# Edge network of a graph kernel: the bucket scatter carries finished 128-column rows, and the per-edge gather goes

## The chip, the cores and the metric

The kernel runs on one core of a Trainium2 chip. The metric is the time of one execution on the device, in microseconds. Before the change it is 15,833.88 us, the median of three runs (15,800.53 to 15,834.84).

## The reference, cut to what matters

Four graph layers stand one after the other, each on the layer norm of the running state and added back to it. There are 12,500 nodes with 128 features and 212,500 edges. The change concerns the second layer and the end of the first.

```python
# end of layer 0
return jax.nn.log_softmax(out, axis=-1)          # out = aggregated rows + b2
...
x = x + _L0_gnn_ref(h, edge_index, ...)
h = jnp.maximum(_layernorm(x, axis=-1), 0.0)
# layer 1: edge network and node network; row, col = src, dst
edge_input = jnp.concatenate([x[row], x[col], edge_attr], axis=-1)   # 128 + 128 + 16
h = jax.nn.silu(edge_input @ eW1 + eb1)
m_ij = jax.nn.silu(h @ eW2 + eb2)
agg = jax.ops.segment_sum(m_ij, row, num_segments=x.shape[0])
update = jax.nn.silu(jnp.concatenate([x, agg], axis=-1) @ nW1 + nb1) @ nW2 + nb2
return x + update
```

The edges come sorted by `dst`. The edge network has to sum its messages by `src`.

## The kernel before, in words

All five engines run programs written by hand, block after block; a block ends when all engines have reached its end. Inside a block the order on each engine is the order of the code, and semaphores are the only ties. The stages in order: sorting help and projections; two attention layers (`attention`), which gather one 512-byte row per edge by indirect DMAs of GpSimd (POOL), 128 edges each; a short block that prepares buckets; the **scatter stage**; the **edge stage**; the node network; the graph convolutions of layers 2 and 3 (`aggregate`), again gathers of POOL.

Edges stand in K = 1664 tiles of 128, of which 1661 hold edges. Source nodes are split into buckets of `BW` = 112 neighbouring nodes, and the scatter stage sorts the edges by bucket: every edge gets a slot in `rec_d`, where each bucket begins at a multiple of 128, so that each of `KT` = 1776 tiles of 128 slots has sources of one bucket.

**Scatter stage** (`for n in range(RB)`, RB = 208 steps of `HALF` = 8 tiles). DVE compares the source buckets with a row of numbers (`pick`, L1832); PE adds these one-hot masks into running counts in two PSUM banks (L1954, L1958); DVE picks each edge's slot out of the counts (`select`, L1842, L1844) and turns it into a whole number (`number`, L1853). ACT loads 16 edge attributes per edge (L1819) and packs destination number and place in the bucket beside them (L1821, L1822): 18 columns (`RW`). POOL then issues eight indirect DMAs, one a tile, from SBUF to `rec_d` (L1971). The record buffers form a ring of four. PE walks through a step in this order: both matmuls L1954, then both L1958, each of which waits for DVE. `side(*beside(n))` puts other work between the steps on PE, DVE, ACT and SP: the log-softmax of layer 0 (steps 0 to 55), layer norm statistics, then for each of 14 groups of 7 node tiles the transposed normed rows, two projections (`tab_b` = source half, `tab` = destination half), the node network's part, and last clearing the sums `F`.

**Edge stage** (NQ = 444 steps of `RQ` = 4 tiles of slots). SP brings the records (L2032) and for every tile one window of 112 rows of `tab_b` (L2035), `LR` = 8 steps ahead at most. POOL gathers the destination rows of `tab`, one indirect DMA a tile (L2049). PE does, in this order within a step, the transposed gathered rows and the window times the transposed one-hot (L2108, L2109), transposes of the one-hots of a later step (L2117), the second layer (L2123) and the sums by source (L2131) of earlier steps. DVE adds a bias (L2072), adds the sums into `F` at the bucket's columns (L2082) and makes one-hots (L2091). ACT copies the transposed one-hots (L2143) and applies Silu twice (L2147, L2150).

Of the kernel before, what the change touches and what calls it, by code (L numbers as in the profile page):

```python
# [29 lines left out]
P = 128  # L30
# [25 lines left out]
BW = 112  # L56
NB = NP // BW
RW = 18
RQ = 4
KT = 1776  # L60
# [4 lines left out]
FILL = 48  # L65
# [17 lines left out]
def build(nc, t, out, stop=99):  # L83
    ctx = ExitStack()
    with ctx:
# [23 lines left out]
        dstT_d = dram("dstT_d", (P, K), I32)  # L109
# [91 lines left out]
        idx_taken = sig("idx_taken")  # L201
        order_in = sig("order_in")
# [30 lines left out]
        dstT = fslot(5).bitcast(I32)  # L233
# [559 lines left out]
        def attention(heads, table, ald_table, ex, whole_rows, next_columns=None, fills=None):  # L793
# [90 lines left out]
            FILLS = KT // FILL  # L884
# [4 lines left out]
            with nc.Block() as block:  # L889
# [40 lines left out]
                def _(sp):  # L930
                    for n in range(NBT):
# [13 lines left out]
                        if fills is not None and 1 <= n <= FILLS:  # L945
                            sp.dma_start(fills[1].rearrange("(p m j) w -> p m (j w)", p=P, m=FILLS)[:, n - 1], empty).then_inc(late_zero.sem, 16)
# [38 lines left out]
                def _(v):  # L985
# [3 lines left out]
                    if fills is not None:  # L989
                        v.memset(blank, 0.0)  # L990
                        linker(v)(v.memset(empty, 0.0))
                        v.memset(empty.rearrange("p (j w) -> p j w", w=RW)[:, :, RW - 1:RW], -1.0).then_inc(dve_a.sem, 1)
# [3 lines left out]
                    linker(v)(v.memset(F[:, :], 0.0))  # L996
# [334 lines left out]
        FIRST_COUNTS, ON_ACT = 28, 76  # L1331
# [11 lines left out]
        with nc.Block() as block:  # L1343
# [18 lines left out]
            def _(sp):  # L1362
# [26 lines left out]
                sp.dma_start(dstT_d, dstT).then_inc(tables_zero.sem, 16)  # L1389
# [50 lines left out]
            def _(v):  # L1440
# [103 lines left out]
                for g in range(G):  # L1544
# [4 lines left out]
                    v.tensor_copy(dstT[:, g * P:(g + 1) * P], PS[:, b * 1024 + 512 + P:b * 1024 + 512 + 2 * P])  # L1549
# [21 lines left out]
            def _(pe):  # L1571
# [29 lines left out]
                for g in range(G):  # L1601
# [4 lines left out]
                    pe.transpose(PS[:, b * 1024 + 512 + P:b * 1024 + 512 + 2 * P], dstF[:, g * P:(g + 1) * P], ident[:, :])  # L1606
# [17 lines left out]
        if stop <= 2: return  # L1624
# [4 lines left out]
                                 (bias_b[0], row(t["L0_gnn_b2"]).broadcast_to([P, D]))],  # L1629
# [4 lines left out]
        attention(1, tab_g2, ald_rows1, ex1, whole_rows[1])  # L1634
# [11 lines left out]
        dst_col, src_bucket, src_loc, tmp_i = in_hs(K, I32), in_hs(K), in_hs(K), in_hs(K, I32)  # L1646
        before_chain = [in_hs(P) for _ in range(HALF)]
        ones = in_hs(P)
        tot, full, upto, begin, tally, spare = (in_hs(NB) for _ in range(6))
        full_i = in_hs(NB, I32)  # L1650
        rec = [in_hs(HALF * RW) for _ in range(4)]
        W4B = QUAD * NB
        picked_b = [in_hs(HALF * NB // 2, BF16) for _ in range(2)]
        chosen = [in_hs(W4B) for _ in range(2)]
        slot_f = in_hs(HALF)
        chains = [bank(g, W4B) for g in range(2)]
        iota_r = bank(7, NB)
        slot_i = [in_hs(HALF, I32) for _ in range(4)]
        above_m, upto_m = in_hs(P // 2, BF16), in_hs(P // 2, BF16)
        base_f, base_i, pm8, p_i = in_hs(NT_B), in_hs(NT_B, I32), in_hs(1), in_hs(2, I32)  # L1660
        with nc.Block() as block:
            @block.sync
            def _(sp):
                sp.dma_start(dst_col, dstT_d).then_inc(loads.sem, 16)
                sp.wait_ge(dve_c.sem, dve_c.after(1))
                sp.dma_start(base_d.rearrange("(c p) -> p c", p=P), base_i).then_inc(loads.sem, 16)
                sp.wait_ge(loads.sem, loads.after(32))
# [17 lines left out]
            def _(v):  # L1685
# [24 lines left out]
                link(v.tensor_scalar(base_i, base_f, float(BW), None, ALU.mult))  # L1710
                v.nop().then_inc(dve_c.sem, 1)

                y = src_loc
                link(v.tensor_scalar(y, srcT[:, 0:K], 0.5, 1.0 / BW, ALU.add, ALU.mult))
                link(v.tensor_copy(tmp_i, y))
                link(v.tensor_copy(src_bucket, tmp_i))
                link(v.scalar_tensor_tensor(src_loc, src_bucket, float(-BW), srcT[:, 0:K], ALU.mult, ALU.add))
                over = tmp_i.bitcast(F32)
                link(v.tensor_scalar(over, src_loc, 0.0, None, ALU.is_lt))
                link(v.tensor_tensor(src_bucket, src_bucket, over, ALU.subtract))  # L1720
                link(v.scalar_tensor_tensor(src_loc, over, float(BW), src_loc, ALU.mult, ALU.add))
                v.wait_ge(pe_b.sem, pe_b.after(1))
        loads.passed(32); pe_a.passed(1); pe_b.passed(1); dve_a.passed(1); dve_b.passed(1); dve_c.passed(1)

        attr_by_row = attr_d.rearrange("(p g c) d -> g c p d", g=G, c=P)
        rows_used = lambda n: min(HALF, (E - n * HALF // P * P + ROW - 1) // ROW - n * HALF % P)
        sent = lambda r, m: 16 * sum(rows_used(n) for n in range(r, 4 * m, 4))
        in_rec = lambda r: rec[r].rearrange("c (j w) -> c j w", w=RW)
        SOFT, NORM = 4, 4
        TURN = 8  # L1730
        NORM_AT = SOFT * NG
        TURN_AT = NORM_AT + NORM
        CLEAR_AT = TURN_AT + TURN * NG
        CLEAR = 8
        in_group = lambda a, q: a[:, q * GW:(q + 1) * GW]
        shared = [in_group(wk, b) for b in range(2)]
        ex_, turned_h, out_b, out_a = (in_group(wk, n) for n in range(2, 6))
        logits, made_b = PS[:, 1024:1024 + GW], PS[:, 2048:2048 + GW]
        mx, nmx, ssum, lns, lse = (sm[:, NT + n * GRP:NT + (n + 1) * GRP] for n in range(5))
        eb1 = W[4]  # L1740

        def beside(n):

            if n < NORM_AT:
                return "soft", n // SOFT, n % SOFT
            if n < TURN_AT:
                return "norm", 0, n - NORM_AT
            if n < CLEAR_AT:
                return "turn", (n - TURN_AT) // TURN, (n - TURN_AT) % TURN
            return "clear", 0, n - CLEAR_AT  # L1750

        with nc.Block() as block:
            @block.sync
            def _(sp):
                def bring(q):
                    sp.wait_ge(pe_a.sem, pe_a.after(q - 1))
                    sp.dma_start(group(shared[q % 2]), rows_of(whole_rows[1], q)).then_inc(more_in[q % 2].sem, 16)

                bring(0)
                for dst, src in ((W[0], t["L1_gnn_eW1"][0:D, :]), (W[1], t["L1_gnn_eW1"][D:2 * D, :]), (W[2], t["L1_gnn_eW2"]),  # L1760
                                 (W[3], t["L1_gnn_nW1"][0:D, :]), (bcol[:, 0:1], colv(t["L1_gnn_nb1"])),
                                 (eb1, row(t["L1_gnn_eb1"]).broadcast_to([P, D])),
                                 (bias_b[1], row(t["L1_gnn_eb2"]).broadcast_to([P, D])), (locT[:, :], loc_d)):
                    sp.dma_start(dst, src).then_inc(loads.sem, 16)
                sp.dma_start(ebi[0:1, :].rearrange("a (q g) -> a q g", g=G), eb_i_d.rearrange("(a g) q -> a q g", a=1))\
                    .then_inc(order_in.sem, 16)
                for q in range(1, NG):
                    bring(q)
                sp.wait_ge(pe_a.sem, pe_a.after(NG))
                sp.dma_start(bias_b[0][0:1, :], row(t["L1_gnn_nb2"])).then_inc(loads.sem, 16)  # L1770
                for q in range(NG):

                    sp.wait_ge(dve_c.sem, dve_c.after(q + 1))
# [9 lines left out]

            @block.scalar
            def _(act):
                link = linker(act, achain)

                def side(what, q, ph):
                    if what == "soft" and ph == 2:
# [806 lines left out]
```

## Time and profile before

| What | Value |
|---|---|
| median of three runs | 15,833.88 us |
| profiled execution: its time, and its span | 15,796.9 us both |
| bucket block, 4872.7 to 4900.5 us | 27.8 us |
| scatter stage, 4900.5 to 7020.4 us | 2119.9 us |
| edge stage, 7020.4 to 9299.3 us | 2278.9 us |
| POOL busy over the span | 11,420.8 us (72%) |
| PE busy over the span | 7551.0 us (48%) |

The profiled execution is 37 us (0.23%) below the median and within the spread of the runs. Shares of the whole span are means over stages with different limits, so the stages are read one by one. Times inside the span count from its start.

### The profile page before, as it was taken

How to read it: one execution, taken by the hardware profiler on the slowest of the kernel's cores; microseconds unless marked ns; L12 is line 12 of the kernel's file. 1: busy time of each engine (PE TensorE's matmuls, PEld its weight loads, DVE VectorE, ACT ScalarE, POOL GpSimd, SP SyncE). 2: the span in 40 equal slices, each digit the busy share in tenths (PEclk: the TensorE clock that was granted, in tenths of full speed). 3: DMA queues.
4: the chain of work that ended last, by engine and by line, in shares of the span. 5: the costliest groups of instructions: out<-in, count | busy, mean ns of one | idle time of the engine just before them, and what ended most of it. 6: DMA issues, size and time to landing. Idle time of an engine off the chain costs nothing. (4 is left out here: it accounts for less than half of the span.)

```text
span 15796.9 us, 167737 instructions
## 1 busy us (share of the span) xinstructions
PE 7551.0 (48%) x37264; PEld 5970.0 (38%) x37264; DVE 6568.2 (42%) x14422; ACT 1622.5 (10%) x4027; POOL 11420.8 (72%) x12019
## 2 busy tenths in 40 slices
PE   2333333333334344327777765555555555455555
PEld 2322232322222122117777753333343333334444
DVE  5555553555555433435555542222232222422222
ACT  4000000000001100003333320000000000100000
POOL 6777775777775777777777757777767777477776
PEclk5666666666655555559999975555555555555555
DMA  4333322222221111124444452222222222122222
GB/s 135 78 74 74 70 62 64 54 54 54 54 54 37 20 31 31 28 36 107 107 107 107 107 86 54 55 55 69 52 62 54 54 54 55 50 54 54 54 54 64
DMA packets 1273684, 998.10 MB, mean 63 GB/s; under 512 B 709963, under 2 KB 1095368, under 8 KB 1270878
## 3 DMA queue, kind: packets, MB, share of 16 engines
q0 software_dynamic: 384320, 685.84, 18.9%
q1 hardware_dynamic: 657222, 276.88, 6.8%
q10 hardware_dynamic: 231160, 24.66, 1.1%
q8 instruction: 327, 5.36, 0.1%
q14 instruction: 655, 5.37, 0.1%
HBM read 867.49 MB, written 132.36 MB: 63 GB/s over the span
## 5 line engine op out<-in xcount | busy, mean ns | idle before, releaser
L714 POOL DMA_INDIRECT wk<-tab,srcT x4903 | 4626.0, 943 | 1672.9 <-issue 1493.6
L744 PE MATMUL PS<-wk 128*128 128x128 f32 x9870 | 2534.3, 438 | 2840.9 <-DMA wk<-tab,srcT 2840.8
L827 POOL DMA_INDIRECT hs<-tab_g,srcT x3322 | 3145.9, 947 | 1019.5 <-issue 1003.0
L744 PEld LDWEIGHTS PS<-wk 128*128 128x128 f32 x9870 | 2173.6, 324 | 3455.5 <-DMA wk<-tab,srcT 3450.0
L777 DVE TENSOR_TENSOR F<-F,PS 128x512 f32 x1248 | 859.4, 689 | 4514.0 <-PE PS L744 4495.5
L2049 POOL DMA_INDIRECT wk<-tab,hs x1776 | 1677.6, 945 | 578.3 <-issue 539.3
L1971 POOL DMA_INDIRECT rec_d<-hs x1661 | 1608.5, 968 | 540.8 <-issue 505.2
L981 PE MATMUL PS<-wk,hs 128*128 128x128 f32 x6656 | 1272.2, 370 | 681.2 <-DVE hs L1014 652.1
L981 PEld LDWEIGHTS PS<-wk,hs 128*128 128x128 f32 x6656 | 1185.2, 276 | 769.9 <-issue 717.0
L1029 DVE TENSOR_TENSOR F<-F,PS 128x126 f32 x3328 | 950.5, 286 | 662.4 <-ACT hs L916 188.6
L1958 PE MATMUL PS<-hs 128*128 128x448 bf16 x416 | 224.6, 540 | 1281.3 <-DVE hs L1842 1281.3
L729 PE MATMUL PS<-wk 1*128 1x512 bf16 x1248 | 741.3, 594 | 130.2 <-DVE wk L653 130.1
L2108 PE MATMUL PS<-ident,wk 128*128 128x128 f32 x1776 | 503.8, 284 | 569.1 <-DMA wk<-tab,hs 563.2
L653 DVE TENSOR_TENSOR wk<-PS,locT 128x1024 f32<-128x1024 f32 x624 | 759.1, 1217 | 0.1
L965 PE MATMUL PS<-ident,wk 128*128 128x128 f32 (+1 forms) x104 | 45.1, 434 | 1408.7 <-ACT wk L906 1408.7
L2072 DVE TENSOR_TENSOR hs<-PS,wts 128x512 f32<-128x512 f32 x444 | 306.9, 691 | 935.6 <-PE PS L2131 891.8
L2109 PE MATMUL PS<-wk,hs 128*128 128x128 f32 x3552 | 630.4, 280 | 0.0
L1958 PEld LDWEIGHTS PS<-hs 128*128 128x128 bf16 x416 | 43.0, 103 | 1526.5 <-DVE hs L1842 1526.5
L2109 PEld LDWEIGHTS PS<-wk,hs 128*128 128x128 f32 x3552 | 561.1, 199 | 0.0
L965 PEld LDWEIGHTS PS<-ident,wk 128*128 128x128 f32 (+1 forms) x104 | 14.8, 142 | 1435.8 <-ACT wk L906 1435.8
L2082 DVE TENSOR_TENSOR F<-F,PS 128x112 f32 x1776 | 476.5, 268 | 183.4 <-DVE F L2082 8.3
L1014 DVE TENSOR_TENSOR hs<-hs,PS 128x1024 f32<-128x1024 f32 x416 | 496.2, 1213 | 66.7 <-PE PS L970 66.7
(424 smaller groups left out, 9874.7 us busy)
## 6 DMA issues: line engine op xcount, KB each, us to landing
hs<-tab_b SPq DMA_DIRECT2D x1776, 56.0 KB
st<-tab SPq DMA_DIRECT2D x6144, 0.5 KB
wk<-tab,srcT POOLq DMA_INDIRECT x4903
wk<-tab ACTq DMA_DIRECT2D x4096, 0.5 KB
hs<-tab_g,srcT POOLq DMA_INDIRECT x3322
wk<-tab,hs POOLq DMA_INDIRECT x1776
rec_d<-hs POOLq DMA_INDIRECT x1661, 2.1
rec_d<-wk SPq DMA_DIRECT2D x37, 432.0 KB
```

What stands on the lines that cost most here:

```text
L653: return v.tensor_tensor(dst, iota_ps[:, 0:w].unsqueeze(1).broadcast_to([P, HALF, w]), loc.unsqueeze(2).broadcast_to([P, HALF, w]), ALU.is ...
L714: pool.indirect_dma_start(gbuf[g % 4 * QUAD + u], None, table, bass.IndirectOffsetOnAxis(srcT[:, edges_of(k)], 0))\
L729: pe.matmul(bank(g % NBK), zeros[:, 0:P], zeros, start=True, stop=False, skip_group_check=True)
L744: last = pe.matmul(to, rows[u], onehot[j], start=False, stop=u == tiles_of(g) - 1, skip_group_check=True)
L777: v.tensor_tensor(cols, cols, bank(g % NBK), ALU.add).then_inc(added.sem, 1)
L827: pool.indirect_dma_start(gt[n % 2][:, j, :], None, table, bass.IndirectOffsetOnAxis(srcT[:, n * BT + j:n * BT + j + 1], 0)).then_inc(half ...
L981: last = pe.matmul(tile_of(in_bank(g), u), gt[s][:, j, 0:D], onehot[j % (2 * HALF)], start=True, stop=True)
L1029: v.tensor_tensor(cols, cols, in_bank(k // QUAD)[:, c + 1:c + P - 1], ALU.add).then_inc(added.sem, 1)
L1971: pool.indirect_dma_start(rec_d, bass.IndirectOffsetOnAxis(slot_i[r][:, j:j + 1], 0), tile_of(rec[r], j, RW), None).then_inc(scattered[r]. ...
L2049: pool.indirect_dma_start(tile_of(b_rows[s], u), None, tab, bass.IndirectOffsetOnAxis(comb[s].bitcast(I32)[:, c:c + 1], 0))\
L2108: pe.matmul(z, tile_of(b_rows[s], u), ident[:, :], is_transpose=True, start=True, stop=False)
L2109: last = pe.matmul(z, tile_of(a_win[s], u), tile_of(combT[d], u), start=False, stop=True)
```

## The change

Each edge's record becomes a finished row: the projection of its destination node plus the product of its 16 attributes with their part of the weight, 128 columns, with the place in the bucket behind it (132 columns, `RW = D + 4`). These rows are made in the scatter stage on PE. The edge stage reads them in slot order and gathers nothing. Buckets are 128 nodes wide (98 buckets instead of 112, 1764 tiles of slots, 441 steps). The log-softmax, the norm and the destination projection now run in a block of their own ahead of the scatter stage, since the rows need the projection; the other side work stays in the scatter stage. `rec_d` is filled with zeros in 42 DMAs of 2.8 MB beside the first attention (16 MB in all before, in 37 DMAs).

```diff
-BW = 112
+BW = P
-RW = 18
+RW = D + 4
-KT = 1776
+KT = 1764
@@ new block: softmax, norm and destination projection, nothing beside it
+                for q in range(NG):
+                    z = z_ps[q % 2]
+                    v.wait_ge(pe_a.sem, pe_a.after(q + 1))
+                    link(v.tensor_reduce(of_group(mx, q), group(z), AX_X, ALU.max))
+                    v.tensor_scalar(of_group(nmx, q), of_group(mx, q), -1.0, None, ALU.mult).then_inc(dve_b.sem, 1)
+                    v.tensor_tensor(in_group(xs, q), in_group(xs, q), z, ALU.add).then_inc(dve_a.sem, 1)
+                    v.wait_ge(dve_a.sem, dve_a.after(q + 1))
+                    stats_of(v, xs, q)
...
+                for q in range(NG):
+                    if q + 1 < NG and q + 1 in norm_on_dve:
+                        norm(q + 1)
+                    v.wait_ge(pe_c.sem, pe_c.after(q + 1))
+                    v.tensor_tensor(group(out_b[q % 2]), group(z_ps[1]), every(eb1), ALU.add).then_inc(dve_c.sem, 1)
@@ scatter stage, SP: what a step brings
+                    sp.dma_start(hotT[r], loc_rows_d.rearrange("g (m j) c -> (g m) (j c)", j=HALF)[n:n + 1, :].broadcast_to([P, HALF * P]))\
+                        .then_inc(loc_in[r].sem, 16)
+                    for j in range(HALF):
+                        sp.dma_start(tile_of(b_win[r], j), tab_b[bass.ds(first[j], P), :]).then_inc(wins_in[r].sem, 16)
@@ scatter stage, ACT
+                def turned_attr(n):
+                    act.wait_ge(attr_turned.sem, attr_turned.after(n + 1))
+                    act.copy(attrT[n % 2], attr_ps).then_inc(attrT_in.sem, 1)
...
+                    if n >= RING3:
+                        act.wait_ge(scattered[r].sem, scattered[r].after(sent(n)))
+                    act.copy(in_rec(r)[:, :, D], loc_g[n // CPG % 2][:, n % CPG * HALF:(n % CPG + 1) * HALF]).then_inc(loc_packed.sem, 1)
+                    for h in range(2):
+                        act.wait_ge(u_made.sem, u_made.after(2 * n + h + 1))
+                        act.copy(in_rec(r)[:, h * QUAD:(h + 1) * QUAD, 0:D], u_ps[h].rearrange("c (j f) -> c j f", f=D))\
+                            .then_inc(u_out.sem, 1)
@@ scatter stage, DVE: one more operation a step
+                def onehot_rows(n):
+                    v.wait_ge(loc_in[r].sem, loc_in[r].after((n // RING3 + 1) * 16))
+                    v.tensor_scalar(hotT[r], hotT[r], pcol[:, 0:1], None, ALU.is_equal).then_inc(hot_ready.sem, 1)
@@ scatter stage, PE: 32 matmuls in two halves, ahead of the counts
+                    if n > 0:
+                        pe.wait_ge(u_out.sem, u_out.after(2 * n - 1 + h))
+                    for u in range(QUAD):
+                        j = h * QUAD + u
+                        z = tile_of(u_ps[h], u)
+                        pe.matmul(z, tile_of(hotT[r], j), tile_of(b_win[r], j), start=True, stop=False)
+                        last = pe.matmul(z, attrT[n % 2], in_edge_w(j), start=False, stop=True)
+                    last.then_inc(u_made.sem, 1)
@@ scatter stage, POOL
-                    pool.wait_ge(packed.sem, packed.after(n * 2 + 2))
+                    pool.wait_ge(loc_packed.sem, loc_packed.after(n + 1))
+                    pool.wait_ge(u_out.sem, u_out.after(2 * n + 2))
@@ edge stage, SP and POOL
+                    sp.dma_start(in_rows(s), rec_d[n * (RQ * P):(n + 1) * (RQ * P), :].rearrange("(u e) w -> e u w", e=P))\
+                        .then_inc(row_in[s].sem, 16)
+                        sp.dma_start(tile_of(a_win[s], u), tab[bass.ds(first[u], P), :]).then_inc(win_in[s].sem, 16)
-                        pool.indirect_dma_start(tile_of(b_rows[s], u), None, tab,
-                                                bass.IndirectOffsetOnAxis(comb[s].bitcast(I32)[:, c:c + 1], 0))\
-                            .then_inc(got[s].sem, 16)
@@ edge stage, PE
-                        pe.wait_ge(got[s].sem, got[s].after((h + 1) * (16 * RQ)))
+                        pe.wait_ge(row_in[s].sem, row_in[s].after((h + 1) * 16))
-                            pe.matmul(z, tile_of(b_rows[s], u), ident[:, :], is_transpose=True, start=True, stop=False)
+                            pe.matmul(z, tile_of(u_rows[s], u, RW)[:, 0:D], ident[:, :], is_transpose=True, start=True, stop=False)
```

PE's order in the scatter stage, before: a step's counts (L1954, L1958, the masks in `hs`), then side work of the softmax (L1918 to L1920).

```order
L1954 MATMUL PS<-hs 128x448 x2
L1958 MATMUL PS<-hs 128x448 x2
L1918 MATMUL PS<-ident,F 128x128
L1919 MATMUL PS<-wk,ident 128x128
L1920 MATMUL PS<-wts,hs 128x128
```

The same place in the changed program: the end of a step's rows (L2110 the one-hot times the window, L2111 the attributes times their weight; the pair stands eight times in a step), the counts (L2092, L2096), a piece of side work (L2123) and the next step's start (L2085 turns its attributes).

```order
L2110 MATMUL PS<-F 128x128
L2111 MATMUL PS<-wk 128x128
L2092 MATMUL PS<-wk 128x392 x2
L2096 MATMUL PS<-wk 128x392 x2
L2123 MATMUL PS<-wts,F 128x128 x7
L2085 MATMUL PS<-ident,wk 128x128
```

The counts have moved behind the rows of their own step; ahead of them PE stood free.

DVE's order in a step of the scatter stage, before (mask, two halves of the selection, the whole number, then softmax side work):

```order
L1832 TENSOR_TENSOR hs<-PS,hs 128x896
L1842 TENSOR_TENSOR hs<-PS,hs 128x448
L1844 TENSOR_REDUCE hs<-hs 128x4
L1842 TENSOR_TENSOR hs<-PS,hs 128x448
L1844 TENSOR_REDUCE hs<-hs 128x4
L1853 CAST hs<-hs 128x8
L1858 TENSOR_REDUCE sm<-PS 128x7
```

And in the changed program, where the one-hot over 1024 columns (L2016) is new and both its operands lie in SBUF:

```order
L2016 TENSOR_SCALAR F<-F,pcol 128x1024
L2023 TENSOR_TENSOR wk<-PS,F 128x784
L2033 TENSOR_TENSOR wk<-PS,wk 128x392
L2035 TENSOR_REDUCE wk<-wk 128x4
L2033 TENSOR_TENSOR wk<-PS,wk 128x392
L2035 TENSOR_REDUCE wk<-wk 128x4
L2044 CAST wk<-wk 128x8
```

The chain from mask to number keeps its order and gets one operation ahead of it.

## Rows read from the trace of the kernel before

**Rows 1.** Busy tenths in 40 slices, from the page.

```profile
PE   2333333333334344327777765555555555455555
POOL 6777775777775777777777757777767777477776
```

**Rows 2.** Stretches: busy us by engine (instructions), granted clock, DMA share, GB/s.

```profile
4872.70:4900.50 27.80, 9.00 (x31) 5.67 (x31) 24.61 (x68) 0.91 (x6) 0.05 (x1) 0.62 0.31 66
4900.50:7020.40 2119.90, 791.90 (x2252) 401.19 (x2251) 838.31 (x1537) 198.03 (x775) 1608.44 (x1661) 0.53 0.17 26
7020.40:9299.30 2278.90, 1692.38 (x14208) 1626.98 (x14209) 1131.53 (x3997) 805.79 (x1333) 1677.62 (x1776) 0.98 0.48 105
```

**Rows 3.** Costliest groups, from the page: busy, mean ns | idle before, releaser.

```profile
L2049 POOL DMA_INDIRECT wk<-tab,hs x1776 | 1677.6, 945 | 578.3 <-issue 539.3
L1971 POOL DMA_INDIRECT rec_d<-hs x1661 | 1608.5, 968 | 540.8 <-issue 505.2
```

**Rows 4.** Timeline of one edge step: start, duration, what, [idle before].

```profile
8002.29 1.47 DVE L2082 TENSOR_TENSOR F<-F,PS 128x112 f32 x4
...
8002.74 0.30 PE L2108 MATMUL PS<-ident,wk 128*128 128x128 f32 x1 [1.17 <-DMA wk<-tab,hs]
...
8003.68 1.01 DVE L2091 TENSOR_SCALAR hs<-iota_row,hs 128x112 f32<-128x112 f32 x4
...
8004.43 0.97 PEld L2123 LDWEIGHTS PS<-wts,hs 128*128 128x128 f32 x8
...
8005.43 1.04 PE L2131 MATMUL PS<-hs 128*128 128x112 f32 x8
...
8005.69 0.60 ACT L2147 ACTIVATE hs<-PS 128x512 f32<-128x512 f32 x1 [0.37 <-PE PS L2123]
...
8006.58 0.69 DVE L2072 TENSOR_TENSOR hs<-PS,wts 128x512 f32<-128x512 f32 x1 [1.90 <-PE PS L2131]
...
8007.75 0.30 PE L2108 MATMUL PS<-ident,wk 128*128 128x128 f32 x1 [1.27 <-DMA wk<-tab,hs]
```

**Rows 5.** Timeline of SP at the edge stage's start, running free.

```profile
7028.73 0.38 SPq L2032 DMA_DIRECT2D hs<-rec_d  x1
...
7031.61 0.40 SPq L2032 DMA_DIRECT2D hs<-rec_d  x1
```

**Rows 6.** Timeline near the edge stage's end, weight loads at the lower clock.

```profile
9275.00 1.83 PEld L2123 LDWEIGHTS PS<-wts,hs 128*128 128x128 f32 x8
```

**Rows 7.** Timeline of one step's counts in the scatter stage.

```profile
5003.87 0.93 PE L1954 MATMUL PS<-hs 128*128 128x448 bf16 x2
...
5006.33 0.55 PE L1958 MATMUL PS<-hs 128*128 128x448 bf16 x1 [0.63 <-DVE hs L1842]
```

**Rows 8.** Groups by line, 4900 to 6700 us: busy, mean ns | idle before.

```profile
L403 ACT ACTIVATE F<-xs,nmr,rstd 128x128 f32<-128x128 f32 x98 | 39.2, 480 | 0.0
...
L1792 ACT ACTIVATE wk<-PS,sm 128x128 f32<-128x128 f32 x98 | 34.5, 374 | 22.7 <-DVE sm L1859 22.6
...
L373 DVE BATCH_NORM_STATS2 st<-xs 128x6 f32<-128x128 f32 x98 | 20.3, 278 | 0.5
...
L1858 DVE TENSOR_REDUCE sm<-PS 128x7 f32<-128x896 f32 x14 | 15.2, 1083 | 0.0
...
L1807 ACT COPY wk<-PS 128x896 f32<-128x896 f32 x14 | 12.6, 897 | 0.0
```

**Rows 9.** Timeline at the program's start: POOL's first gather beside two casts.

```profile
39.57 1.03 DVE L1468 CAST hs<-hs 128x1664 f32<-128x1664 int32 x1 [12.59 <-PEq L259]
...
40.28 1.61 POOL L1349 DMA_INDIRECT wk<-dst_d,hs  x1 [34.28 <-POOLq L259]
...
40.74 1.03 DVE L1470 CAST hs<-hs 128x1664 f32<-128x1664 int32 x1
```

**Rows 10.** DMA queues, from the page: packets, MB, share of 16 engines.

```profile
q0 software_dynamic: 384320, 685.84, 18.9%
q1 hardware_dynamic: 657222, 276.88, 6.8%
```

More of the change, by code:

```diff
@@ new lines, in _, with norm @@
+                v.nop().then_inc(h1_ready.sem, 1)
+                def norm(q):
+                    sg, dg = (group(in_group(a, q)) for a in (xs, hs))
+                    m3, r3 = (of_group(a, q).unsqueeze(2).broadcast_to([P, GRP, D]) for a in (mean, rstd))
+                    link(v.tensor_tensor(dg, sg, m3, ALU.subtract))
+                    v.wait_ge(normed_in.sem, normed_in.after(q))
+                    v.scalar_tensor_tensor(dg, dg, 0.0, r3, ALU.max, ALU.mult).then_inc(normed_in.sem, 1)
@@ L1949, in _, with turn_attr, slots @@
-                for n in range(RB):
+                def turn_attr(n):
+                    r = n % RING3
+                    pe.wait_ge(attr_in[r].sem, attr_in[r].after((n // RING3 + 1) * 16))
+                    pe.wait_ge(attrT_in.sem, attrT_in.after(n))
+                    pe.transpose(attr_ps, attr[r], ident[:, :]).then_inc(attr_turned.sem, 1)
+                def slots(n):
                     pe.wait_ge(onehot_ready.sem, onehot_ready.after(n + 1))
@@ L2005, in build @@
+        hot = [in_hs(RQ * P) for _ in range(LR)]
+        combT, h1, msg = ([wk[:, (2 * n + d) * RQ * P:(2 * n + d + 1) * RQ * P] for d in range(2)] for n in range(3))
+        bases = wk[0:1, 6 * RQ * P:6 * RQ * P + KT].bitcast(I32)
+        in_rows = lambda s: u_rows[s].rearrange("e (u w) -> e u w", w=RW)
         starts = ebi[0:1, :].rearrange("a (g u) -> a g u", u=QUAD)
+        at_base = lambda n, eng: nc.values_load_multi_w_load_instructions(
+            bases[0:1, bass.ds(n * RQ, RQ)], engines=[eng], min_val=0, max_val=NP - P,
+            skip_runtime_bounds_check_because="the table holds first nodes of buckets")[1]
@@ L2016, in _ @@
-            @block.vector
-            def _(v):
-                v.tensor_tensor(starts[:, :, 1:QUAD], starts[:, :, 1:QUAD],
-                                starts[:, :, 0:1].broadcast_to([1, K // QUAD, QUAD - 1]), ALU.subtract)
-        loads.passed(64)
-        at_base = lambda n, eng: nc.values_load_multi_w_load_instructions(
-            bases[0:1, bass.ds(n * RQ, RQ)], engines=[eng], min_val=0, max_val=NP,
-            skip_runtime_bounds_check_because="the table holds first nodes of buckets")[1]
@@ L2053, in _ @@
-                for n in range(NQ):
-                    gather(n, n % LR, n // LR)
+                pool.memset(F[:, :], 0.0).then_inc(edge_clear.sem, 1)
             def steps(eng, step):
```

595 lines of the change are left out of this document (339 added, 256 removed).

## The prediction

> **What bounds the kernel now.** I read the page first, then the stretches by stage, then the timeline of single steps. On the page, POOL is busy seven tenths in nearly every slice while PE mostly stands at two to five tenths [rows 1]. POOL is as busy as it can be there: an indirect DMA takes 945 to 968 ns of it, and behind each stand about 0.3 us that are put down to issue (505.2 us for 1661, so 0.30 us) [rows 3]. A scatter so costs (1608.5 + 505.2) / 1661 = 1.27 us, a gather (1677.6 + 539.3) / 1776 = 1.25 us. The scatter stage holds 1661 scatters: 1661 x 1.27 = 2114 us of its 2119.9 [rows 2, 3]. The edge stage holds 1776 gathers: 2217 us of its 2278.9, the rest being its start and end. Both stages run at POOL's pace.
>
> One step of the edge stage takes 8007.75 - 8002.74 = 5.01 us, four gathers. PE waits 1.27 us in it for gathered rows; DVE waits 1.90 us for PE [rows 4]. So the step has room when the gathers go. In the scatter stage PE is busy 791.90 of 2119.9 us and DVE 838.31 [rows 2]; a step is 8 x 1.27 = 10.2 us.
>
> **The change part by part.**
>
> *Edge stage, gathers gone.* The next limit is the engine with the longest step. PE: a step has 32 matmul instructions (a float32 product is two, a transpose one: 8 transposes, 12 products). Eight weight loads take 0.97 us at the higher clock [rows 4], so 32 take 3.88 us as an upper price; the timeline bounds it from below: 8005.43 + 1.04 - 8002.74 = 3.73 us holds all of a step, with the last one's latency inside. Windows of 128 instead of 112 columns change only L2131, where the weight load is as long as the product. DVE: bias 0.69, four sums 1.47, four one-hots 1.01 us [rows 4], 3.2 us. SP, running free, starts a step every 7031.61 - 7028.73 = 2.88 us [rows 5], and it now issues the same five DMAs. ACT has three passes of 0.60 us [rows 4]. The transfers: 4 windows of 64 KB and 4 x 128 rows of 528 bytes are 0.53 MB; the hardware queue moved 276.88 MB in 6.8% of 15,797 us, 258 GB/s while busy [rows 10], so 2.1 us. PE is therefore next, and each engine hands over with two steps between, so little waiting comes on top. I take 3.7 us (bounds 3.55 and 4.2). The clock: it was granted at 0.98 with PE busy 74% [rows 2], the level of 2.4 GHz, and PE will be busier. Start and end cost 2278.9 - 444 x 5.05 = 37 us before, of which some 5 us are a block of its own for weights that is now gone; I take 30. After: 441 x 3.7 + 30 = 1662 us. **-617 us.**
>
> *Softmax, norm and projection, until now hidden beside POOL's scatters, stand alone.* First 14 groups of softmax. DVE: maximum 1.08, a small negation (0.2), a sum over 896 columns like it 1.08, seven statistics at 0.278 = 1.95: 4.3 us. ACT: 7 x 0.374 = 2.6 us. PE: 21 instructions, 2.5 to 4.8 us by the two clocks (eight loads 0.97 or 1.83 us) [rows 4, 6, 8]. DVE bounds: 14 x 4.3 = 60 us, and 4 us until the first rows are there. Then about ten small operations for mean and scale, 6 us. Then 14 groups of norm and projection: ACT copies 896 columns in 0.90 us and norms every other group (7 x 0.40 = 2.8 us, from 39.2 / 98); DVE norms the others; PE again has 21 instructions a group [rows 8]. Transposes, copy and products follow each other through one PSUM region; between 2.9 us (clock high) and 4.8 (low) a group, I take 3.9, the middle: 55 us. End and block borders 5 us. That is 130 us. The preparation loses some 8 us of work on source buckets; the scatter stage's first step has more ahead of its first scatter (nine DMAs, 32 matmuls, copies), about 11 us. **+133 us** (bounds 105 and 175).
>
> *Scatter stage.* POOL issues as many scatters as before; the row is longer, but gathers of 512 bytes cost POOL no more than scatters of 72 [rows 3]. So 10.2 us a step stays, if the others keep up. PE: 33 instructions, 8.3 us for products and the four counts together at the lower clock (33 x 0.229 = 7.5 us by rows 6 as an upper price, plus 0.8), then the serial chain of the counts, 5003.87 to 5006.88 = 3.0 us [rows 7] of which 0.8 is already counted, and side work, some 0.9 us a step on average: at most 11.4 us at the lower clock, 7.5 at the higher (33 x 0.121 = 4.0, + 3.0, + 0.5). The clock was 0.53 here [rows 2], with 37% of PE busy. With bursts of 32 products in a row I expect much of each burst at the higher level; the ring of three records lets a long step be made up. So PE stays under 10.2 us. DVE: 4.0 us a step before (838.31 / 208), now the one-hot over 1024 columns (1024 / 1664 of a 1.03 us cast [rows 9]: 0.65 us), and less side work. Transfers a step: 0.54 MB scattered, 0.52 MB broadcast, 0.52 MB windows, 0.07 MB attributes. The software queue moved 685.84 MB in 18.9%, 230 GB/s [rows 10]: 2.4 us, the others 4.3 us at 258 GB/s; 6.7 of 10.2 us. Nothing there: **0 us** (bounds 0 and 208 x 1.2 = +250, if PE sets the pace at the lower clock).
>
> *The new one-hot against POOL.* Beside two casts of 1.03 us POOL's first gather took 1.61 us instead of 0.94 [rows 9]: operations of DVE from SBUF to SBUF hold up an indirect DMA. The new one lasts 0.65 us; bounds are 0 and 0.65 us a step, 0 and +135 us. A scatter that needs the memory only at one moment of its 1.27 us meets it half the time and then waits half of it: 0.65 x 0.65 / (2 x 1.27) = 0.17 us. I take 0.2 us, and 13 us for side work with two operands in SBUF: 208 x 0.2 + 13 = **+55 us**. The Trainium skill (SBUF — State Buffer, Who interferes with whom) says that a DVE operation in a two-port mode and GpSimd exclude each other for the whole instruction; by it each one-hot would stop POOL in full, +135 us, and the sum would be 80 us higher. Rows 9 agree that there is a stop and show a shorter one.
>
> *Small ones.* The fill of 119 MB instead of 16 runs beside the first attention, where slices are at POOL's pace; 2.8 MB at 258 GB/s are 11 us of a batch of 32 x 1.25 = 40 us. If gathers landed late in each of 42 batches by 1 us it would be 42 us; I take 0. Fewer buckets save a few counts at the start, under POOL's scatters there: 0.
>
> **Sum.** -617 + 133 + 0 + 55 = -429 us. The profiled execution would take 15,797 - 429 = 15,368 us; the median of runs lies 37 us above its profile, so I predict **15,405 us**.
>
> **The rivals.**
>
> 1. *PE falls behind POOL in the scatter stage* (at the lower clock, 11.4 us a step by the bound above). For it: the clock of 0.53 and the counts, whose chain of four hand-overs now stands behind 32 products in PE's order. Against: seven tenths of that time is solid matmul work, and the edge stage had the high clock. Price 0.6 to 1.2 us x 208 = +125 to +250 us: 15,530 to 15,655, middle 15,590.
>
> 2. *The one-hot stops POOL in full*: +80 us, 15,485. For it rows 9, where one DMA lost 0.67 us to two casts. Against it: also rows 9, as two casts of 2.06 us together cost only 0.67.
>
> 3. *The edge step does not come down to PE's work*, since hand-overs (ACT, DVE, PE, each behind the others) or windows landing late bind at 4.5 us: 441 x 0.8 = +353, 15,760. Against: SP at 2.9 us and two steps of distance.
>
> 4. *Slower than before: the edge stage loses the high clock.* At 32 x 0.229 = 7.3 us a step [rows 6], 441 x 3.6 = +1590 us, 16,990. It decides when the mean step passes 3.7 + 429 / 441 = 4.67 us, so with 27% of the steps at the lower clock. Near the end of the stage the lower clock did come back for a few steps [rows 6]. Against: 0.98 over the whole stage, with more waiting than will be left.
>
> 5. *All better*: norms at the high clock, step 3.6, no stall of POOL: -15 - 44 - 55, 15,290.
>
> **How the numbers follow.** Forecast 0.60, its own range 15,320 to 15,500. Rival 1: 0.17, rival 2: 0.08, rival 3: 0.05, rival 4: 0.05, rival 5: 0.05. The 8-in-10 range must hold the forecast and most of rivals 1 and 2: 15,270 to 15,640. A measurement of this kernel tells about 0.3% (47 us) from no change. Faster: all but rival 4, part of rival 3: 0.92; same 0.02; slower 0.06.
>
> **What the profile after would show.** Right: no POOL work in the edge stage, PE busy over nine tenths at clock near 1, a step of 3.6 to 3.9 us between first products; a block of 125 to 140 us with PE and DVE at work and POOL idle ahead of the first scatter; scatters spaced 1.27 us with one in eight longer, POOL's idle time there put down to issue. Wrong: POOL waiting in the scatter stage for ACT's copies or for slot numbers (rival 1); scatters of 1.5 us and more beside the one-hot, once in every step (rival 2); PE idle in the edge stage for windows, DVE or ACT (rival 3), or its clock at 0.5 (rival 4). The prediction fails most easily on the two stages whose PE work exists in no row: the rows made in the scatter stage, and an edge step with nothing to wait for.

## The result and the profile after

| | before | after |
|---|---|---|
| median of four runs, us | 15833.7 (15800.5 to 15834.8) | 15354.6 (15323.4 to 15357.8) |
| profiled span, us | 15796.9 | 15321.6 |

The ratio after to before is 0.9696 (95% interval 0.9682 to 0.9709): 479 us less by the medians, 475 by the profiles, where 429 were forecast. The forecast time was 15,405 us, the measured one is 15,355.

The page of the kernel after, busy tenths in 40 slices, answers to [rows 1]:

```profile
PE   2333333233333666665999955555555555455555
...
POOL 6777775777774577776000057777577777477776
PEclk5666666666666888787999955555555555555555
```

POOL has four slices of zero: the edge stage. There PE stands at nine tenths. The slices of the scatter stage ahead of it have PE at 6 and a granted clock of 7 to 8 tenths, where [rows 2] had 0.53.

Two rows of the page's costliest groups, and the two DMA queues, after [rows 3] and [rows 10]:

```profile
L2149 POOL DMA_INDIRECT rec_d<-F,wk x1661 | 1651.4, 994 | 607.7 <-issue 497.3
...
q0 software_dynamic: 327488, 666.28, 16.8%
q1 hardware_dynamic: 980756, 713.58, 16.3%
```

The gathers of the edge stage are gone. A scatter takes 994 ns on the mean and not 968. The stretches between stage borders, with the columns of [rows 2] (bucket preparation; softmax, norm and projection; scatters; edge stage):

```profile
4883.50:4905.70 22.20, 6.10 (x22) 4.58 (x22) 9.40 (x53) 0.00 (x0) 0.95 (x1) 0.58 0.04 1
4905.70:5051.50 145.80, 84.97 (x588) 79.64 (x588) 84.34 (x177) 68.74 (x261) 2.74 (x1) 0.84 0.33 98
```

```profile
5068.70:7226.30 2157.60, 1344.84 (x7998) 1162.15 (x7996) 868.79 (x1621) 304.34 (x853) 1651.42 (x1661) 0.82 0.60 165
7226.30:8823.00 1596.70, 1569.60 (x14112) 1568.48 (x14112) 1123.53 (x3970) 800.56 (x1324) 10.98 (x1) 0.99 0.58 149
```

In the last row PE is busy 98% of the stretch at a granted clock of 0.99, the level of 2.4 GHz, and makes 14,112 instructions: 0.111 us each, 32 a step. A step of it in the timeline (start, duration, what, [idle before]), after [rows 4]:

```profile
7999.97 0.27 PE L2268 MATMUL PS<-ident,hs 128*128 128x128 f32 x1
...
8000.24 0.69 DVE L2227 TENSOR_TENSOR wk<-PS,wts 128x512 f32<-128x512 f32 x1 [0.62 <-PE PS L2289]
...
8001.73 1.06 PE L2282 MATMUL PS<-wts,wk 128*128 128x128 f32 x8
...
8002.63 1.06 PE L2289 MATMUL PS<-hs,wk 128*128 128x128 f32 x8
...
8003.52 0.27 PE L2268 MATMUL PS<-ident,hs 128*128 128x128 f32 x1
```

PE no longer waits, and DVE waits for PE. The products of L2269 run from 7250.53 to 8811.18 us: 3.54 us a step.

Where the 475 us are, by the time at which the same work ends in both traces:

| part | before, us | after, us | difference | forecast |
|---|---|---|---|---|
| all up to the last scatter of the second attention (4868.0, 4878.9) | | | +11 | 0 |
| from there to the first scatter of edge rows | 32.5 | 189.8 | +157 | +133 |
| first to last of these 1661 scatters | 2116.8 | 2156.6 | +40 | +55 |
| from there to the end of the edge stage | 2282.0 | 1597.9 | -684 | -617 |
| the rest | | | +1 | 0 |

### The profile page after: what moved, and what is told of

Read it like the earlier page. It is cut to its first block and busy times, and to the rows that moved or that the text cites. A ratio compares the mean times of both kernels' runs of the same rounds, so it can differ in the third digit from the quotient of the medians.

```text
span 15321.6 us, 185197 instructions
## 1 busy us (share of the span) xinstructions
PE 8064.3 (53%) x43529; PEld 6750.6 (44%) x43529; DVE 6653.4 (43%) x14631; ACT 1781.0 (12%) x4344; POOL 9807.9 (64%) x10246
## 5 line engine op out<-in xcount | busy, mean ns | idle before, releaser
L748 PE MATMUL PS<-wk 128*128 128x128 f32 x9870 | 2531.9, 437 | 2844.0 <-DMA wk<-tab,srcT 2843.8
L748 PEld LDWEIGHTS PS<-wk 128*128 128x128 f32 x9870 | 2171.4, 324 | 3457.8 <-DMA wk<-tab,srcT 3452.8
L2149 POOL DMA_INDIRECT rec_d<-F,wk x1661 | 1651.4, 994 | 607.7 <-issue 497.3
L987 PEld LDWEIGHTS PS<-wk,hs 128*128 128x128 f32 x6656 | 1175.7, 274 | 781.4 <-issue 728.6
L2110 PE MATMUL PS<-F 128*128 128x128 f32 x3328 | 836.7, 342 | 531.2 <-DVE F L2016 350.9
L2110 PEld LDWEIGHTS PS<-F 128*128 128x128 f32 x3328 | 676.0, 252 | 571.2 <-DVE F L2016 333.8
L2111 PE MATMUL PS<-wk 128*128 128x128 f32 x3328 | 802.5, 331 | 0.0
L2111 PEld LDWEIGHTS PS<-wk 128*128 128x128 f32 x3328 | 667.8, 249 | 0.0
L2269 PE MATMUL PS<-wk,hs 128*128 128x128 f32 x3528 | 610.9, 275 | 0.0
L2033 DVE TENSOR_TENSOR wk<-PS,wk 128x392 f32<-128x392 f32 x416 | 233.5, 561 | 831.6 <-PE PS L2092 829.5
L2240 DVE TENSOR_TENSOR F<-F,PS 128x128 f32 x1764 | 504.1, 286 | 182.1 <-DVE F L2240 7.2
L2269 PEld LDWEIGHTS PS<-wk,hs 128*128 128x128 f32 x3528 | 533.3, 191 | 0.0
```

Source lines behind the costliest of these rows:

```text
L748: last = pe.matmul(to, rows[u], onehot[j], start=False, stop=u == tiles_of(g) - 1, skip_group_check=True)
L987: last = pe.matmul(tile_of(in_bank(g), u), gt[s][:, j, 0:D], onehot[j % (2 * HALF)], start=True, stop=True)
L2110: pe.matmul(z, tile_of(hotT[r], j), tile_of(b_win[r], j), start=True, stop=False)
L2111: last = pe.matmul(z, attrT[n % 2], in_edge_w(j), start=False, stop=True)
L2149: pool.indirect_dma_start(rec_d, bass.IndirectOffsetOnAxis(slot_i[r][:, j:j + 1], 0), tile_of(rec[r], j, RW), None).then_inc(scattered[r]. ...
L2269: last = pe.matmul(z, tile_of(a_win[s], u), tile_of(combT[d], u), start=False, stop=True)
```

## The experiments

All are edits of the kernel after. "Excess" is the sum, over the 1660 distances from one scatter's start to the next, of what each has above 1.274 us: 4.3 us before, 43.6 after. The expectations call PE, DVE and ACT by their names TensorE, VectorE and ScalarE. Their "port theory" is that an operation of VectorE which works in SBUF alone keeps POOL out of SBUF, and so from issuing an indirect DMA, while it runs. Where no ratio is given, the kernel was executed once, and the reading rests on stretches of its trace.

**1. The one-hot with its operand in PSUM.**

```
+v.tensor_copy(bank(7, P + 1)[:, P:P + 1], pcol[:, 0:1])
...
-v.tensor_scalar(hotT[r], hotT[r], pcol[:, 0:1], None, ALU.is_equal)
+v.tensor_tensor(hotT[r], bank(7, P + 1)[:, P:P + 1].broadcast_to([P, HALF * P]), hotT[r], ALU.is_equal)
```

(The first line stands once, in the bucket preparation.)

> The one-hot over 1024 columns in the scatter stage is compared with a node number per partition that stands in PSUM, as a product of two tensors, in place of a comparison with a scalar on SBUF alone (0.748 us each). Port theory: the short form locks POOL out of SBUF; without it the pitch of the scatters goes from 1.299 back to about 1.275 us, the excess over 1.274 us falls from 43.6 us to under 10, and the kernel is some 40 us faster than the changed one (15,315), although the one-hot itself grows to about 1.2 us (VectorE then has 4.9 of 10.2 us a step). Rival A, the stage's transfers (rows of 516 bytes, windows, DMA share 0.60) slow POOL's issues: pitch and time stay. Rival B, any VectorE instruction stops POOL while it runs: the excess grows to 60 to 90 us.

Measured: ratio to the kernel before 0.9677 (0.9661 to 0.9693), 15290.1 us against 15802.0 in the same rounds; span 15285.6. The mean distance of scatters is 1.278 us, the excess 8.6 us. The timeline of this kernel, one step:

```profile
6004.21 0.96 POOL L2151 DMA_INDIRECT rec_d<-F,wk  x1 [0.30 <-issue]
6004.87 1.22 DVE L2017 TENSOR_TENSOR F<-PS,F 128x1024 f32<-128x1024 f32 x1
6005.48 0.97 POOL L2151 DMA_INDIRECT rec_d<-F,wk  x1 [0.30 <-issue]
```

A scatter that begins in the middle of the one-hot takes its ordinary 0.97 us, though the one-hot is now 1.22 us long. In the kernel after it looks like this:

```profile
5507.86 0.75 DVE L2016 TENSOR_SCALAR F<-F,pcol 128x1024 f32<-128x1024 f32 x1
```

```profile
5508.18 1.27 POOL L2149 DMA_INDIRECT rec_d<-F,wk  x1 [0.31 <-issue]
```

The scatter began 0.43 us before the one-hot's end and is 0.30 us too long. Of the 208 one-hots, 121 have a scatter that starts inside them. Where that scatter starts 0.1 to 0.7 us before the one-hot's end, it is longer by that rest less 0.13 us (groups by rest: 0.06, 0.11, 0.23, 0.31, 0.43, 0.51 us). The 15 that start within its first 0.09 us lose nothing. Together these starts hold 26 us of the 43.6.

A scatter already under way is not safe either:

```profile
5518.66 1.19 POOL L2149 DMA_INDIRECT rec_d<-F,wk  x1 [0.30 <-issue]
5518.99 0.75 DVE L2016 TENSOR_SCALAR F<-F,pcol 128x1024 f32<-128x1024 f32 x1
```

The one-hot starts 0.33 us into this scatter, and the scatter ends 0.12 us after the one-hot's end, 0.22 us late. That holds for all 36 scatters into which a one-hot starts 0.12 to 0.48 us after their own start (other side work in SBUF just ahead left out): each ends 0.12 us after the one-hot, up to 0.36 us late, 7 us in all. Where the one-hot starts 0.5 us or more into a scatter (59 cases), the scatter keeps its 0.97 us, and it is the one-hot that waits: it then shows up to 0.96 us for 0.75. Why the turn lies there is open.

Is it the place of the operand, or the form (a comparison with a scalar became a product of two tensors)? The trace of experiment 1 answers, as 14 additions of side work there are products of two tensors that all lie in SBUF:

```profile
5212.59 1.08 DVE L2065 TENSOR_TENSOR xs<-xs,wts 128x896 f32<-128x896 f32 x1
5212.74 1.78 POOL L2151 DMA_INDIRECT rec_d<-F,wk  x1 [0.30 <-issue]
```

Of the scatters that start inside these additions, 13 are 0.18 to 0.81 us too long, 7 us in all and most of what is left; copies of side work from PSUM (L2055, 1.09 us) lengthen none. So the form alone doesn't help; the operand in PSUM does. The port theory holds; rivals A and B fall.

**2. No one-hot at all.** Its instruction is replaced by an empty one.

> The scatter stage's one-hot is left out: the products take the node numbers as they came, so rows carry other values; all transfers, products and scatters stay. Port theory: the pitch of the scatters falls to about 1.275 us, the stage from 2156.6 to about 2117 us. Rival A (transfers slow the issues): it stays at 1.299. If this kernel and the one with the operand in PSUM give the same pitch, the longer form costs POOL nothing at all.

Measured: distance 1.278 us, excess 8.2 us, span 15286.2. That equals experiment 1, so the form with an operand in PSUM costs POOL nothing that can be seen. The transfers, the same in both, don't slow the issues. (A row of the table has 528 bytes, by 264 KB for 512 rows, and not 516 as the expectations say.)

**3. Every row's products twice.**

```
-for u in range(QUAD):
-    j = h * QUAD + u
+for u in range(2 * QUAD):
+    j = h * QUAD + u % QUAD
```

> In the scatter stage every product that makes a row (two a row) is made twice into the same place, 32 more TensorE instructions a step of eight scatters. Now TensorE is busy 6.5 of 10.4 us a step at a granted clock of 0.82. Theory (there is slack, and a busier TensorE keeps a higher clock): 32 more at 0.11 us are 3.5 us, some 10.0 of 10.4 us, clock near 1: the stage stays within 60 us of 2157. The prediction's first rival at its price (0.21 us each at the lower clock, 6.8 us more): 13.3 us a step, the stage 600 us longer. Either way it shows how near that rival was.

Measured: span 15315.3, the scatters from 5069.3 to 7218.2 us, 2148.9 for 2156.6. The stretch, with the columns of [rows 2]:

```profile
5069.30:7219.20 2149.90, 1822.38 (x14622) 1653.74 (x14621) 867.60 (x1621) 324.22 (x853) 1643.66 (x1661) 0.98 0.60 165
```

PE is busy 85% of it, the granted clock is 0.98, and POOL doesn't wait for it. The prediction's first rival was not merely absent: with nearly twice the work PE still keeps up, at a granted clock of 0.98, the level of 2.4 GHz.

**4. Start value of the second attention's sums from PSUM.**

```
-linker(v)(v.tensor_copy(F[:, :], sums_from.broadcast_to([P, WIN + 3 * P])))
+linker(v)(v.tensor_copy(bank(3, P + 1)[:, P:P + 1], sums_from))
+linker(v)(v.tensor_copy(F[:, :], bank(3, P + 1)[:, P:P + 1].broadcast_to([P, WIN + 3 * P])))
```

> The start value of the second attention's sums is copied over 13,056 columns from a column in PSUM, not from one in SBUF. Port theory: the copy of 6.96 us beside which one gather took 7.56 us becomes one of some 13.6 us beside which gathers take 0.94 us, as beside the 10.9 us memset of the kernel before; the last gather of that attention comes 6.6 us earlier (4767.8 for 4774.4) and all after it too, 0.04% of the time. Rival A (an issue beside the copy was stopped by something else, the barrier or a full queue): one gather of 7 us stays. Rival B: VectorE is late by 6.7 us for its first softmax, gathers wait for that, and the last one comes where it did.

The place in the timeline of the kernel before, after, and with this edit:

```profile
2730.28 0.94 POOL L827 DMA_INDIRECT hs<-tab_g,srcT  x1 [0.30 <-issue]
2730.37 10.94 DVE L996 MEMSET F<- 128x13056 f32 x1 [2.71 <-issue]
2731.53 0.94 POOL L827 DMA_INDIRECT hs<-tab_g,srcT  x1 [0.30 <-issue]
```

```profile
2731.73 6.96 DVE L1005 COPY F<-bcol 128x13056 f32<-128x13056 f32 x1
2731.94 7.56 POOL L831 DMA_INDIRECT hs<-tab_g,srcT  x1 [3.85 <-POOLq L834]
```

```profile
2737.79 13.76 DVE L1006 COPY F<-PS 128x13056 f32<-128x13056 f32 x1
2737.81 0.94 POOL L831 DMA_INDIRECT hs<-tab_g,srcT  x1 [3.83 <-POOLq L834]
2739.05 0.94 POOL L831 DMA_INDIRECT hs<-tab_g,srcT  x1 [0.30 <-issue]
```

The memset of before left the gathers alone. The copy that replaced it holds one gather for its whole length, and the copy from PSUM, twice as long, holds none. The second attention's gathers, first to last, take 2080.8 us for 2087.2: the local gain of 6.4 us is there. The time isn't: 0.9697 (0.9681 to 0.9713), span 15325.1. In the profiled execution six us were lost ahead of this place, in a short block of small DMAs between two stages (16.6 us for 10.6) that the edit doesn't touch; why all four runs (15318.8 to 15326.9 us) show no gain is open. Experiment 8 takes this up.

**5 and 6. The gathers put back on POOL, four or two a step, read by nobody.**

```
+for n in range(NQ):
+    for u in range(4):
+        if n > 0: pool.wait_ge(spare_in[u].sem, spare_in[u].after(16 * n))
+        pool.indirect_dma_start(unread[u], None, tab_b, ...)
```

> The four gathers per step of the kernel before (rows of 128 columns by source node) are put back into the edge stage, on POOL, into tiles that nobody reads; no engine waits for them but the end of the stage. POOL theory (they were the limit of 5.07 us a step): 1764 gathers at 1.25 to 1.30 us are 2205 to 2290 us; the stage goes from 1598 to 2225 to 2310 us, the time to about 16,030. The products of the stage still step at 3.54 us if the gathers cost POOL alone; if they also take SBUF or queue time from the others, that step rises, above 3.6.

> As the kernel with four gathers a step, but two: 882 at 1.25 to 1.30 us are 1103 to 1147 us, less than the stage's 1598. Theory (the step is the longest of the engines' times, TensorE's 3.54 us now): nothing changes, stage and time within 10 us. Rival (the gathers' transfers or VectorE's two-port comparisons collide with them and slow the step): the step rises above 3.6 us, the stage by 30 us or more.

Measured with four: 15982.4 us, span 15980.7; the gathers run from 7254.7 to 9478.5 us, 1.26 us each. The stretch up to PE's last product, and the rest:

```profile
7233.30:8831.00 1597.70, 1569.90 (x14112) 1568.56 (x14112) 1137.33 (x3970) 800.12 (x1324) 1190.04 (x1247) 0.99 0.77 200
8831.00:9480.00 649.00, 0.00 (x0) 0.00 (x0) 0.00 (x0) 0.00 (x0) 490.25 (x520) 0.50 0.21 53
```

PE steps at 3.54 us as without them, and then all wait 649 us for POOL. So the gathers cost the old stage POOL's issue time and nothing else: PE's step is not slowed beside them, at a DMA share of 0.77. Only VectorE's one-hots of the edge stage, comparisons in SBUF, are longer beside the gathers, 303 ns for 280 on the mean, and VectorE has room for that. With the gathers back the kernel is slower than the one before (15804.1 in that session): it then pays for the new block and keeps the old limit.

With two a step PE's step is again 3.54 us, its products end nearly as without gathers (8825.9 us for 8820.6, in a stage that began 4 us later), but the time is 15401.5 us, 78 more by the span. The expectation "nothing changes" missed, through the edit itself:

```profile
L2216 POOL DMA_INDIRECT wk<-tab_b,srcT x882 | 836.8, 949 | 801.2 <-DMA wk<-tab_b,srcT 714.4 <-issue 86.8
```

With two tiles only, POOL waits 714.4 us for its own gathers to land before it reuses a tile; a pair takes 3.71 us, and the last gather comes at 8888.8, past PE's end. That is the latency of a gather with a ring of two, not POOL's issue time.

**7. PE work taken from or added to the edge step.** The first leaves out the transpose of the rows, the second doubles that of the one-hot:

```
-pe.matmul(z, tile_of(u_rows[s], u, RW)[:, 0:D], ident[:, :], is_transpose=True, start=True, stop=False)
...
-for u in range(RQ):
-    last = pe.transpose(tile_of(bank(2 + d), u), tile_of(hot[s2], u), ident[:, :])
+for u in range(2 * RQ):
+    last = pe.transpose(tile_of(bank(2 + d), u % RQ), tile_of(hot[s2], u % RQ), ident[:, :])
```

> The edge stage's four transposes that bring the scattered rows into the sum are left out (the rows' part is missing from the result; their loads stay): 28 TensorE instructions a step for 32. TensorE theory: 28 times 0.11 is 3.10 us, the next limit is VectorE's 3.2 us or SP's 2.9; the step falls from 3.54 to 3.1 to 3.25 us, the stage from 1598 to 1420 to 1470 us. Rival (the step is set by a loop of waits, one add into the sums after the other, or by transfers): it stays at 3.5.

> The edge stage's four transposes of the one-hot are made twice into the same place: 36 TensorE instructions a step for 32. TensorE theory: 36 times 0.1106 is 3.98 us, the stage 1598 + 441 times 0.44 = 1792 us, the time about 15,550. Rival (TensorE has slack): within 30 us of no change.

Measured: spans 15141.3 and 15523.7. The edge stretches of the two kernels:

```profile
7233.60:8641.20 1407.60, 1379.02 (x12348) 1377.14 (x12348) 1118.94 (x3970) 757.74 (x1324) 10.98 (x1) 0.99 0.66 169
```

```profile
7234.00:9023.50 1789.50, 1763.06 (x15876) 1762.33 (x15876) 1122.49 (x3970) 800.54 (x1324) 10.98 (x1) 0.99 0.52 133
```

The steps are 3.11, 3.54 and 3.97 us for 28, 32 and 36 instructions: 0.111 us each in all three, PE busy 98 to 99%. The shorter stage, 1407.6 us, came out below the 1420 to 1470 expected, since no other limit was met. The step is PE's instructions and nothing besides; even at 3.1 us neither DVE (1118.94 / 441 = 2.5 us of work) nor SP binds.

**8. The new block, and all that helped.** Signals of the norms apart (first, with PE's wait split alike), first rows loaded ahead of the bucket preparation (second; the wait for the table moves to the norms):

```
-if q + 1 not in norm_on_dve:
-    act.wait_ge(normed_in.sem, normed_in.after(q + 1))
...
-v.wait_ge(normed_in.sem, normed_in.after(q))
-v.scalar_tensor_tensor(dg, dg, 0.0, r3, ALU.max, ALU.mult).then_inc(normed_in.sem, 1)
+v.scalar_tensor_tensor(dg, dg, 0.0, r3, ALU.max, ALU.mult).then_inc(act_c.sem, 1)
```

```
+for q in range(SHARED):
+    sp.dma_start(group(wk[:, q * GW:(q + 1) * GW]), rows_of(whole_rows[1], q)).then_inc(more_in[q].sem, 16)
 sp.wait_ge(dve_c.sem, dve_c.after(1))
 sp.dma_start(base_d.rearrange("(c p) -> p c", p=P), base_i).then_inc(loads.sem, 16)
-sp.wait_ge(loads.sem, loads.after(16))
```

> In the block between the buckets and the scatter stage ScalarE and VectorE count their groups of the normalisation on a signal each, in place of one shared signal that makes every group wait for the one before it on the other engine. Theory (that order, and not TensorE at its lower clock, makes a pair of groups take 10.2 us): a pair has 4.5 us of ScalarE (norm 2.7, two copies 0.9) and 5.4 us of VectorE (two of 1.09 for the norm, two additions of 1.09, and gaps), so it takes 6 to 7 us, the block some 25 us less. Rival (TensorE's products and transposes at 0.21 us, or the addition behind every product, set the pace): within 5 us of no change.

> The first four loads of the sums' rows are issued ahead of the bucket preparation, and the table of first nodes (1792 values of 4 bytes) is waited for only before the norms, not at the end of the preparation. Theory: TensorE's first product of the softmax part comes right behind the preparation, at about 4896 and not 4909.4 us; all later by 13 us less, 15,308 by the clock of the changed kernel's profile. Rival: the loads land no earlier, or the norms wait for the table: under 4 us.

> The four changes together: one-hot with its operand in PSUM, start value from PSUM, norms counted apart, rows loaded early. If they add: 36 + 0 to 7 + 25 + 13 us less than the changed kernel, 74 to 81 us, a ratio to the kernel before of 0.9645 to 0.9650 where the changed one has 0.9696. If the parts overlap (a gain in the block is taken back by the fill of the scatter stage): 0.966 or more.

> The same without the start value from PSUM. If the stop of one gather beside the copy costs the program its 6.6 us, this one is 6 us slower than all four together (0.0004 of the ratio); if other waits take that time back, the two are equal, as the single run of that change suggests.

Norms apart: the block takes 145.8 us as before, a miss. The timeline of that kernel, one pair of groups:

```profile
4986.96 1.09 DVE L1876 TENSOR_TENSOR wk<-PS,wts 128x896 f32<-128x896 f32 x1 [1.98 <-PE PS L1807]
4987.97 1.08 DVE L1868 TENSOR_TENSOR hs<-xs,sm 128x896 f32<-128x896 f32 x1
4989.09 1.09 DVE L1869 SCALAR_TENSOR_TENSOR hs<-hs,rstd 128x896 f32<-128x896 f32 x1
4990.23 1.75 PE L1794 MATMUL PS<-ident,hs 128*128 128x128 f32 x7 [3.31 <-DVE hs L1869]
4991.78 2.37 PE L1807 MATMUL PS<-wts,wk 128*128 128x128 f32 x14
...
4994.19 1.09 DVE L1876 TENSOR_TENSOR wk<-PS,wts 128x896 f32<-128x896 f32 x1 [4.01 <-PE PS L1807]
...
4997.26 1.09 DVE L1876 TENSOR_TENSOR wk<-PS,wts 128x896 f32<-128x896 f32 x1 [1.98 <-PE PS L1807]
```

The pair still takes 10.3 us (4986.96 to 4997.26). DVE's norm of a group stands behind its addition for the group before; PE's transposes wait for that norm (3.31 us idle), PE's products stand behind those transposes, and the next addition waits for them. It is a loop through two queues, which the shared signal did not make. That issuing DVE's norm a group earlier opens it is argued only.

Rows early: the preparation falls from 22.2 to 11.4 us, and the softmax starts at once where it had waited:

```profile
4894.36 0.40 SPq L1683 DMA_DIRECT2D base_d<-hs  x1
4905.80 3.27 SPq L1751 DMA_DIRECT2D wk<-whole_rows  x4
...
4909.44 0.47 PE L1785 MATMUL PS<-ident,F 128*128 128x128 f32 x1 [15.28 <-DMA wk<-whole_rows]
```

(kernel after: 11.4 us from the issue of the small table to the next block, then 3.6 us for rows), against, with the edit:

```profile
4884.27 3.32 SPq L1684 DMA_DIRECT2D wk<-whole_rows  x4
...
4895.96 0.30 PE L1784 MATMUL PS<-ident,F 128*128 128x128 f32 x1 [1.09 <-PEq L1680]
```

The block itself then takes 149.8 us for 145.8, so 6.8 us stay of the 13 expected; and the span is 15329.6, no gain. The three gather stages behind the edge stage, which no edit touches, together take 5 to 7 us more in all three kernels with this edit (6505.0, 6503.9 and 6503.5 us from the edge stage's end to the program's end, for 6498.3 after and 6499.5 with norms apart). Why is open.

All four: 15284.8 us (15283.2 to 15285.3), ratio 0.9664 (0.9651 to 0.9677); without the start value from PSUM 15292.1 (15288.6 to 15292.3), 0.9668 (0.9655 to 0.9682). The two sets of five runs don't overlap and lie 7 us apart, though the ratios' intervals alone would not tell them apart. That is the price of the stopped gather: in the two traces the second attention's gathers, first to last, take 2082.0 and 2088.5 us. Against the kernel after the four give 0.0032 of the time, some 50 us, for 74 to 81 expected: norms gave nothing, and the early rows gave back what they won. It has the lowest ratio here of the kernels that compute everything, with experiment 1 (0.9677) as most of its gain; the intervals of these two overlap.

## Why the prediction was right, point by point

- **The edge stage's bound** was right, and experiments 5 and 7 show both halves: POOL's issues made the 5.05 us, PE's instructions make the new step. The term was mis-sized: 3.54 us, not 3.7, because 32 instructions at 0.111 us leave no gap between them; the forecast took room for hand-overs that aren't there. That gives 441 x 0.16 = 71 us; start and end, at 37 us and not 30, take 7 back, and with the roundings 67 us were missed. The lower bound of the step was given as 3.55.
- **The high clock** was kept, 0.99 for 0.98; rival 4 is out. Rival 3 as well: experiment 7 puts the next limit below 3.11 us, so DVE's 3.2 us was read too high.
- **The block on its own** was 157 us, not 133. The forecast's start of the scatter stage held: 17.2 us from the block's end to the first scatter for 5.8 before, +11 (the 27.8 us of the "bucket block" in the table before run to the first scatter: 22.1 of preparation and these 5.8). Two steps failed. The preparation saved none of its 8 us (22.2 us, 22.1 before), as it ends with the landing of a small table (11.4 us), not with DVE's work. And a norm and projection group took 5.0 us (13 distances from 4982.6 to 5047.3) for 3.9: the forecast weighed PE's clock and saw no loop between DVE's and PE's orders. That loop is read from the timeline; no experiment opened it. Softmax took 3.9 us a group for 4.3.
- **The scatter stage at POOL's pace** was right. PE's side was priced too high: experiment 3 doubles that work at no cost. Of rival 1 the clock was the wrong part: 0.82 here, 0.98 when busier.
- **One-hot against POOL**: 35 us are gone in experiment 1 (43.6 less 8.6 us of excess), for 42 forecast from 0.2 us each; side work 4 us (7 by the lengths of its scatters) for 13. The reasoning was close: 121 of 208 one-hots have a scatter that starts inside, and most of these wait for the rest. It lacked the scatters under way that are held to 0.12 us past the one-hot's end; [rows 9] had that already, a gather that ends at 41.89 us behind a cast that ends at 41.77. The Trainium skill (SBUF — State Buffer, Who interferes with whom) says that whoever issues first has the port pair for the whole instruction and the other blocks; the copy of 6.96 us with its gather of 7.56 agrees in full. What rival 2 made of it, a whole one-hot lost each time, is refuted: one that starts inside loses the rest only, one under way 0.36 us at most, and late in a scatter it is VectorE that waits. On the mean a one-hot of 0.75 us cost 0.17 us.
- **The first part** was forecast at 0 and cost 11 us. Some 6.5 are the copy that took the place of a memset, a line of the change that the forecast didn't price. The other 4 lie scattered over the first 2680 us, where kernels with the same program there differ by 2 us and more; no cause is shown. It is not the larger fill of `rec_d`, which the forecast took at 0: beside it the first attention's gathers take 2082.4 us from first to last, for 2081.6 before.

The misses sum to -67 + 24 - 15 + 11 = -47 us; with the +1 of the rest that is the distance of 429 to 475. The misses on the edge stage (-67) and on the new block (+24) are of opposite sign, so part of how close the total came is luck.

## What to carry to other kernels

When the engine that sets a stage's pace is relieved, count the next engine's instructions and take the pace of each from a place where it ran without a gap; beside two steps of slack nothing comes on top. An edit that touches VectorE beside indirect DMAs is worth a look at its form: a copy, a comparison with a scalar or an addition of two tensors, all in SBUF, stops an indirect DMA that starts inside it until it ends, and held one that was under way by up to 0.36 us, while the same work with an operand in PSUM, up to twice as slow, costs nothing if VectorE has the time. A memset here stopped none. Work taken out of a covered place should be priced as a loop through every engine's order, not by its slowest engine.

## What the hardware showed beyond that

- A small write costs its landing: 1792 values of four bytes took 11 us from issue until the next block, and not waiting there cut the preparation from 22 to 11 us.
- A scatter of 528 bytes a row costs POOL what one of 72 bytes did: 1.278 us without the one-hot for 1.275 before.
- PE's granted clock in the scatter stage went from 0.53 (busy 37%) over 0.82 (busy 62%) to 0.98 (busy 85%), so adding work there made each instruction shorter: 281 ns on the mean for L2110 in experiment 3, 342 in the kernel after.
